# Experts with four buffers of target rows, loops by four experts, and the wait for a scatter's landing at the next issue

**Profile.** One profiled execution on the slowest core, in us unless ns is written; L12 is line 12 of the kernel. 1 busy time (PEld: TensorE's weight loads), 2 busy tenths in 40 slices (PEclk: granted clock), 3 DMA queues, 4 the chain that ended last, 5 costly groups with the idle time before them and its releaser, 6 DMA issues. The chain is left out here.

```text
span 3622.6 us, 67356 instructions
## 1 busy us (share of the span) xinstructions
PE 3146.6 (87%) x20900; PEld 2722.9 (75%) x20900; DVE 2386.8 (66%) x5098; ACT 1720.7 (47%) x4024; POOL 1449.5 (40%) x2172
## 2 busy tenths in 40 slices
PE   3499999976999999769999986899999845999997
PEld 1389888864888898558889874788988724887786
DVE  2466776666677666766766766576677654777775
ACT  2255655512555555135555641465565302555553
POOL 0143443323334333323433423243344156777776
PEclk6699999966999999679999996899999957999999
DMA  8401100021001010210101012010110124999997
GB/s 278 164 26 38 41 26 32 18 79 65 23 31 41 26 38 13 87 58 28 41 26 38 26 56 74 27 42 26 38 41 12 68 71 130 235 243 242 237 238 159
DMA packets 171856, 288.04 MB, mean 80 GB/s; under 512 B 27201, under 2 KB 104897, under 8 KB 161585
## 3 DMA queue, kind: packets, MB, share of 16 engines
q1 hardware_dynamic: 118544, 199.91, 16.1%
q0 software_dynamic: 38400, 67.36, 9.9%
q10 hardware_dynamic: 14752, 18.88, 1.5%
HBM read 212.60 MB, written 73.58 MB: 79 GB/s over the span
## 5 line engine op out<-in xcount | busy, mean ns | idle before, releaser
L473 POOL TENSOR_TENSOR attnT<-scaled,attnT 128x256 fp32r<-128x256 f32 x256 | 188.9, 738 | 888.6 <-ACT attnT L550 887.0
L674 DVE TENSOR_TENSOR pT<-bank,pT 128x512 fp32r<-128x512 f32 (+3 forms) x768 | 401.6, 551 | 47.2 <-ACT pT L563 44.9
L537 ACT ACTIVATE probs<-psS,nmax 128x128 f32<-128x128 f32 (+7 forms) x512 | 388.8, 759 | 26.7 <-DVE nmax L655 26.7
L563 ACT ACTIVATE pT<-bank 128x512 fp32r<-128x512 f32 (+3 forms) x768 | 353.7, 503 | 98.2 <-PE bank L811 92.5
L655 DVE TENSOR_REDUCE nmax<-psS 128x1 f32<-128x128 f32 (+7 forms) x512 | 383.7, 750 | 4.5 <-PE psS L796 4.3
L92 PE MATMUL bank<-pT,lat 128*128 128x256 f32 (+1 forms) x1280 | 367.4, 287 | 0.0
L93 PE MATMUL bank<-pT,lat 128*128 128x256 f32 (+1 forms) x1280 | 360.5, 282 | 0.0
L94 PE MATMUL bank<-pT,lat 128*128 128x256 f32 (+1 forms) x1280 | 359.7, 281 | 0.0
L811 PE MATMUL bank<-ident,probs 128*128 128x128 f32 x2304 | 340.9, 275 | 17.6 <-DVE pT L674 17.2
L611 DVE TENSOR_REDUCE ss<-sq 128x4 f32<-128x512 f32 x256 | 175.3, 685 | 239.9 <-ACT sq L516 239.9
L459 POOL TENSOR_TENSOR newt<-newt,newton 128x16 f32<-128x16 f32 x256 | 68.7, 268 | 660.3 <-DVE rn L639 645.2
(11 more groups left out here) (266 smaller groups left out, 9443.6 us busy)
## 6 DMA issues: line engine op xcount, KB each, us to landing
wqk<-wqk_split SPq DMA_DIRECT2D x32, 1280.0 KB, 5.5
wvo<-wvo_split SPq DMA_DIRECT2D x32, 1024.0 KB, 4.8
gu_raw<-in_w_gate SPq DMA_DIRECT2D x64, 352.0 KB, 4.7
gu_raw<-in_w_up SPq DMA_DIRECT2D x64, 352.0 KB, 6.4
dn_raw<-in_w_down SPq DMA_DIRECT2D x64, 256.0 KB, 3.8
wqk_split<-part ACTq DMA_DIRECT2D x10, 1024.0 KB, 7.8
acc<-in_x SPq DMA_DIRECT2D x10, 1024.0 KB, 7.8
wvo_split<-vo ACTq DMA_DIRECT2D x16, 512.0 KB, 7.7
```

Of the source, the lines that this page charges most:

```text
L473: nc.gpsimd.tensor_tensor(attnT[:, 1, h, at], scaled[u % 2][:], attnT[:, 0, h, at].bitcast(F32), ALU.subtract).then_inc(S["attn_low"], 1)
L537: nc.scalar.activation(probs[n % 4][:, 0:(t + 1) * P], psS[:, n % 2, 0:(t + 1) * P], ACT.Exp, bias=nmax[:, n % 4:n % 4 + 1], scale=1.0, ac ...
L563: nc.scalar.activation(pT[u % 2][:, 0, 4 * c:4 * c + k, (n % 2) * P:(n % 2 + 1) * P], psT[c][:, 0:k * P].rearrange("p (j q) -> p j q", q=P ...
L674: nc.vector.tensor_tensor(pT[u % 2][:, 1][at], psT[c][:, 0:k * P].rearrange("p (j q) -> p j q", q=P), pT[u % 2][:, 0][at].bitcast(F32), AL ...
```

**Old kernel.**

- median of 3 runs: 3627.8 us (3621.85 to 3650.45)
- profiled execution, its time / its span: 3624.43 us / 3622.6 us
- TensorE busy: 3146.6 us (87%)
- VectorE busy: 2386.8 us (66%)
- ScalarE busy: 1720.7 us (47%)
- GpSimd busy: 1449.5 us (40%)
- queue of indirect DMAs: 67.36 MB, 9.9% of the 16 engines' span
- queue of the weight loads: 199.91 MB, 16.1%

**Task.**

```python
buf = jnp.zeros((E, CAP, H), x.dtype).at[flat_e, p].add(x[rows] * valid[:, None])
g = jnp.einsum('ech,ehi->eci', buf, w_gate)
u = jnp.einsum('ech,ehi->eci', buf, w_up)
y = jnp.einsum('eci,eih->ech', jax.nn.silu(g) * u, w_down)
y_tok = y[flat_e, p] * (topk_w.reshape(-1) * valid)[:, None]
return jnp.zeros((n, H), x.dtype).at[rows].add(y_tok)
```

**Modification.** There are four buffers `give` of target rows in place of two, and the loops of all compute engines take four experts per turn (with four before and four after the loop) in place of two. `set_give` waits for the scatter of four experts earlier, `scatter` itself waits for the copy and for the landing of the scatter before it, and ScalarE waits by itself for the scatter that reads the `y` that it writes. GpSimd's explicit wait ahead of the last scatter goes, as `scatter` has it now.

```diff
@@ -43,6 +43,7 @@
 CHALF = CAP // P
 SCALE_ROUTE = 2.5
 TAIL = INNER - P
+GIVES = 4
 GU = 3 * P
 QUAD = 4
 QUADS = TILES // QUAD
@@ -1348,7 +1349,7 @@
     two = range(2)
     table = sb(st, "table_sb", [P, EXPERTS, CHALF, 2], I32)
     take = [sb(st, f"take{i}", [P, CHALF, 2], I32) for i in two]
-    give = [sb(st, f"give{i}", [P, CHALF, 2], I32) for i in two]
+    give = [sb(st, f"give{i}", [P, CHALF, 2], I32) for i in range(GIVES)]
     rows = [sb(st, f"rows{i}", [P, CHALF, DIM]) for i in two]
     rowsT = [sb(st, f"rowsT{i}", [P, 2, CHUNKS, CAP], F32R) for i in two]
     gu_raw = [sb(st, f"gu_raw{i}", [P, CHUNKS, 2, INNER]) for i in two]
@@ -1367,16 +1368,16 @@
     dn_in = [sem("e_dn_in0"), sem("e_dn_in1")]
     block = st.enter_context(nc.Block())
 
-    def every(body, peeled=2):
+    def every(body):
 
         def run(eng):
-            for e in range(peeled):
-                body(e, e % 2, e // 2, e == 0, False)
-            with eng.Fori(peeled // 2, EXPERTS // 2 - 1) as i:
-                body(2 * i, 0, i, False, False)
-                body(2 * i + 1, 1, i, False, False)
-            body(EXPERTS - 2, 0, EXPERTS // 2 - 1, False, False)
-            body(EXPERTS - 1, 1, EXPERTS // 2 - 1, False, True)
+            for e in range(GIVES):
+                body(e, e % 2, e // 2, e, e == 0, False)
+            with eng.Fori(1, EXPERTS // GIVES - 1) as i:
+                for j in range(GIVES):
+                    body(GIVES * i + j, j % 2, GIVES // 2 * i + j // 2, j, False, False)
+            for e in range(EXPERTS - GIVES, EXPERTS):
+                body(e, e % 2, e // 2, e % GIVES, False, e == EXPERTS - 1)
         return run
 
     @block.sync
@@ -1423,36 +1424,38 @@
                 nc.gpsimd.indirect_dma_start(rows[k][:, h, :], None, m["xn_rows"],
                                              bass.IndirectOffsetOnAxis(take[k][:, h, 0:1], 0)).then_inc(gathered[k], 16)
 
-        def set_give(e, k):
-
-            if not (isinstance(e, int) and e < 2):
-                hold(pool, S["added"], 16 * CHALF * (e - 1))
-            nc.gpsimd.tensor_copy(give[k][:], table[:, bass.ds(e, 1)].squeeze(1)).then_inc(S["give_set"], 1)
-
-        def scatter(e, k):
+        def set_give(e, j):
+
+            if not (isinstance(e, int) and e < GIVES):
+                hold(pool, S["added"], 16 * CHALF * (e - GIVES + 1))
+            nc.gpsimd.tensor_copy(give[j][:], table[:, bass.ds(e, 1)].squeeze(1)).then_inc(S["give_set"], 1)
+
+        def scatter(e, k, j):
             hold(pool, S["y_made"], CHALF * e + CHALF)
+            hold(pool, S["give_set"], e + 1)
+            if not (isinstance(e, int) and e < 1):
+                hold(pool, S["added"], 16 * CHALF * e)
             for h in range(CHALF):
-                nc.gpsimd.indirect_dma_start(m["sum_rows"], bass.IndirectOffsetOnAxis(give[k][:, h, 0:1], 0),
+                nc.gpsimd.indirect_dma_start(m["sum_rows"], bass.IndirectOffsetOnAxis(give[j][:, h, 0:1], 0),
                                              y[k][:, h, :], None, compute_op=ALU.add).then_inc(S["added"], 16)
 
-        def body(e, k, o, first, last):
+        def body(e, k, o, j, first, last):
             if not (isinstance(e, int) and e + 2 >= EXPERTS):
                 gather(e + 2, k)
             if not first:
-                set_give(e - 1, 1 - k)
+                set_give(e - 1, (j - 1) % GIVES)
             if not (isinstance(e, int) and e < 2):
-                scatter(e - 2, k)
+                scatter(e - 2, k, (j - 2) % GIVES)
 
         for i in range(EARLY, CHOICES):
             scatter_choice(m, i, S["table_full"])
         pool.wait_ge(S["table_in"], 16)
         gather(0, 0, True)
         gather(1, 1, True)
-        every(body, 4)(pool)
-        set_give(EXPERTS - 1, 1)
-        scatter(EXPERTS - 2, 0)
-        pool.wait_ge(S["added"], 16 * CHALF * (EXPERTS - 1))
-        scatter(EXPERTS - 1, 1)
+        every(body)(pool)
+        set_give(EXPERTS - 1, (EXPERTS - 1) % GIVES)
+        scatter(EXPERTS - 2, 0, (EXPERTS - 2) % GIVES)
+        scatter(EXPERTS - 1, 1, (EXPERTS - 1) % GIVES)
         pool.wait_ge(S["added"], 16 * CHALF * EXPERTS)
 
     @block.scalar
@@ -1469,13 +1472,15 @@
                 nc.scalar.activation(rowsT[k][:, 0, :, h * P:(h + 1) * P], psT[h][:].rearrange("p (c n) -> p c n", n=P),
                                      ACT.Copy).then_inc(S["turned_high"], 1)
 
-        def weighted(e, k):
+        def weighted(e, k, j):
             act.wait_ge(S["give_set"], e + 1)
+            if not (isinstance(e, int) and e < 2):
+                act.wait_ge(S["added"], 16 * CHALF * (e - 1))
             for h in range(CHALF):
                 act.wait_ge(S["down_made"], CHALF * e + h + 1)
-                nc.scalar.activation(y[k][:, h, :], outs[h], ACT.Copy, scale=give[k][:, h, 1:2].bitcast(F32)).then_inc(S["y_made"], 1)
-
-        def body(e, k, o, first, last):
+                nc.scalar.activation(y[k][:, h, :], outs[h], ACT.Copy, scale=give[j][:, h, 1:2].bitcast(F32)).then_inc(S["y_made"], 1)
+
+        def body(e, k, o, j, first, last):
             dn_high(e, k, o)
             if not last:
                 high_rows(e + 1, 1 - k)
@@ -1485,11 +1490,11 @@
             act.wait_ge(S["inner_made"], 2 * e + 2)
             nc.scalar.activation(hT[k][:, 0], inner[:], ACT.Copy).then_inc(S["inner_high"], 1)
             if not first:
-                weighted(e - 1, 1 - k)
+                weighted(e - 1, 1 - k, (j - 1) % GIVES)
 
         high_rows(0, 0)
         every(body)(act)
-        weighted(EXPERTS - 1, 1)
+        weighted(EXPERTS - 1, 1, (EXPERTS - 1) % GIVES)
 
     @block.vector
     def _(dve):
```

**Outcome.** The kernel needs nearly the same time, 0.34% less.

The kernel after takes 3614.5 us in the median of 20 runs (3610.39 to 3622.92), the kernel before, run beside it, 3624.09 us (3614.32 to 3657.2). The ratio is 0.9966 with a 95% interval from 0.9953 to 0.9980: faster by about 12 us, with an interval from 7 to 17 us. (The two medians are 9.6 us apart, a quotient of 0.9974, which lies inside the interval.) The profiled execution took 3610.8 us, its span 3609.0 us.

What follows compares the result with a forecast made beforehand. The prediction took TensorE to bound the stage of the experts, with slack in the scatters' chain. Earlier gathers (3 us) and five scatters at the end (3 us) sum to 6 us: 3627.8 - 6, about 3622 us, range 3612 to 3634 us.

Steps and rivals of the forecast that it cites:

- TensorE sets the pace: Stage of the experts: TensorE is busy 139.15 of 140 us and waits only 6.3 us for gathered rows over 500 us.
- The chain from scatter to scatter has slack: Stage of the experts: behind a nearly always busy TensorE, time cut from this chain, 20 to 65 us over 64, is mostly hidden.
- An earlier gather gives back at most 7 us; I take 3: Stage of the experts: earlier gathers save TensorE's waits for rows, at most about 7 us over 64 experts; 3 us taken.
- The 6.3 us of the bound: TensorE's waits for gathered rows over 500 us (56 experts), the most an earlier gather can give back there.
- the half: Stage of the experts: 3 us taken as the saving by earlier gathers, out of at most about 7 us.
- 0.3 to 1.0 us per expert leaves the chain: From a landing to the next scatter's issue: the copy moves ahead, so each expert's step shortens by 0.3 to 1.0 us.
- Five scatters at the end save 0.6 us each, 3 us: After TensorE's last expert: some five scatters follow one another, each saving 0.6 us in full, 3 us in all.
- the two terms of 3 us: 3 us from earlier gathers in the stage of the experts and 3 us from five scatters after TensorE's last expert.
- The way to slower: Loop bodies twice as long, fetched again in 14 turns at 5.03 us each: about 3692 us; slower by over 1%, chance 0.06.

**Why the direction was right and the size too small.**

The prediction was 3622 us, 6 us under the 3627.8 us of before; measured were 3614.5 us, a ratio of 0.9966, or about 12 us (7 to 17). The profiled pair shows 8.4 us less in the experts and 0.5 us more behind them.

The main cause of the outcome is the place of the wait. With the wait for the landing moved back ahead of the copy of the target rows, four buffers and loops by four kept, the kernel took 3621.46 us; the kernel that differs from it only by that wait standing at the issue took 3613.26 us, 8.2 us less. With the wait moved back the stage of the experts took 553.9 us from the first to the last silu, against 555.7 us before and 547.3 us after, and TensorE waited for gathered rows again, 5.2 us (from 3080 to 3580 us) against 6.3 us and 0.3 us. (Neither of these two has the scatter's wait for the finished copy; taken out of the kernel after by itself, it left the stage at 548.5 us.) In the change the copy is done while the scatter is still on its way, so in the middle of the stage 0.84 us in place of 1.14 us pass from a landing to the next issue.

- "TensorE sets the pace": right as a floor. Most steps from one expert to the next are 8.74 us, before and after; after, TensorE is busy 139.95 of 140 us. This caps the gain. Before, 13 of 61 steps were longer, by 9.3 us together, and there TensorE did not set the pace.
- "The chain from scatter to scatter has slack": this step failed. One turn of the scatters before, with a wait for the landing in it (37 of 56 turns), 1.14 us to the issue, 1.93 us to the second issue and 5.9 us to the landing, is 8.97 us, against TensorE's 8.74 us. GpSimd issues gathers and scatters in one order, so scatters that fall behind hold up the gathers, and TensorE waits for rows. TensorE at 99% busy looked like a bound engine with others waiting for it, but two chains of nearly the same length were there. With GpSimd filling a spare tile of 128 x 1024 floats between the landing and the copy of the target rows, the kernel took 75 us longer (ratio 1.0202), where slack would have hidden some of it.
- "An earlier gather gives back at most 7 us; I take 3": this term was mis-sized, as it rested on that slack. ScalarE's silus, one for each expert, show that the stage became 8.4 us shorter. The 6.3 us of the bound are only what TensorE's matmuls waited for rows; the same stalls are longer at the weight loads of that line, 8.9 us in 12 places. And the half had no reason: nearly all of the waiting went.
- "0.3 to 1.0 us per expert leaves the chain": 0.30 us in the middle of the stage, the low end, and more only in the 11 of 37 turns whose copy took 0.79 us or longer. The copy's time as the profile shows it was not what the chain lost: 0.80 us of issue stand ahead of the scatter with the copy in its old place and in its new one, and a second small copy between the landing and the issue made the step only 0.04 us longer (1.18 us).
- "Five scatters at the end save 0.6 us each, 3 us": wrong in sign, and only two scatters follow TensorE's last product. From the last silu to the end it was 25.2 us before and is 25.7 us. There the old step, copy and all, took 0.40 us and the new one takes 0.77 us. So the two terms of 3 us missed in opposite directions, and that their sum came as near as it did is in part luck.
- The way to slower, loops of twice the length that are fetched again in each turn at 5.03 us: it did not come. With the longer loops TensorE is busy 140.00 of 140 us in two of the three stretches read, and the queue that loads instructions (q8) moved 75 packets in the whole execution, against 72 before. The Trainium skill, "Runtime: NRT & Kernel Launch", section "Instruction fetch mechanics", says that a taken branch to a place outside the window of instructions held forces a fetch before the engine goes on. No run here shows such a cost.

What stays open: the trace puts 7.9 us on the experts and what follows them, which is inside the interval of the ratio (7 to 17 us), as are the 9.6 us between the medians. In the profiled pair 5.7 us more lie ahead of the experts, where the code is the same and where the six kernels profiled differ by up to 8.4 us (first silu at 3034.5 to 3042.9 us) with no link to their edits. Nor is it shown how much of the 8.4 us comes from gathers issued earlier and how much from gathers that land sooner (5.5 us in place of 5.9 us), or what the change is worth in the 19 turns in which GpSimd's own work was as long as the wait for the landing.

**What to carry to other kernels.**

Add up one turn of each serial chain (wait, issue, landing) and set it beside the busiest engine's own turn (here 8.97 us beside 8.74 us): a busy share of 99% did not mean that the other chain had slack. Work that needs no result of a transfer belongs ahead of the wait for its landing; what that gains ends where the other chain's length begins. Look for an engine's stalls under all the names that the profile gives them, matmuls and weight loads, and "issue" too; one stall can stand under two names, so they are compared and not added.

**What the runs showed of the hardware that was not expected.**

- In the loop of before, a copy that had waited for a landing could grow without delaying the scatter behind it. Copies of 0.18 to 0.74 us all had 0.89 to 0.91 us from their start to the issue (26 turns); behind copies of 0.79 us and more the issue came 0.16 or 0.17 us after the copy's end (11 turns). With a second small copy in the same place, one copy and 0.80 us of issue became two copies and 0.62 us, and landing to issue went from 1.14 to 1.18 us.
- The last scatter of before was issued 0.27 us after a landing, with no instruction of the sequencer in between:

```profile
3606.21 5.29 DMA out<-y,give
3611.50 0.27 issue
3611.76 1.55 POOL out L1435
```

After, and in the kernel after without the scatter's wait for the copy, an instruction of GpSimd's sequencer (POOLq L169) stands in between, and it is 0.77 and 0.75 us. Whether that form of the wait is the reason was not tried.
